# Pair products of a recommendation model in quarters, with low pairs first in the odd half tiles

### What is the reference?

```python
dense_out = mlp(dense, [bw0, bw1, bw2])            # 13 -> 512 -> 256 -> 128, relu
sparse_embeds = emb_tables[arange(26)[None, :], sparse]      # 26 tables of 12500 x 128
features = concatenate([dense_out[:, None, :], sparse_embeds], axis=1)   # 512 x 27 x 128
inter = einsum('bnd,bmd->bnm', features, features)
interacted = inter[:, triu_rows, triu_cols]        # 351 pairs
out = mlp(concatenate([dense_out, interacted], axis=-1), [tw0, tw1, tw2, tw3, tw4])
                                                   # 479 -> 1024 -> 1024 -> 512 -> 256 -> 1, relu
```

### Which lines change?

Pair products come in 4 chunks of a half tile in place of 2, and the order puts long products between them. All odd half tiles, not only half tile 1, make their low pairs (14 columns) and high pairs (12 columns) in two sets of matmuls, the low ones before the last features have come. The last slot's layout is changed so that a high copy takes 4 instructions in place of 5; the moves of low pairs are 6 and are all issued by SyncE. Stage X is done in two parts. The weight pieces 12 to 16 and the wide row are loaded after half tile 1's X; layer 2's pieces now come ahead of layer 3's. The first gathers wait for the indices of 4 gathers only. The features are cut 4, 3, 4, 2 in place of 4, 4, 4, 1. Three dense products (ZD) and the split of weight pieces move from ahead of tile 0 to within it.

```diff
 LOW_J = [12, 9, 6, 3]
-LAST_SLOT, LAST_ROWS = 16, 2
+LAST_SLOT = 17
-LOW_MOVES = 5
+LOW_MOVES = 6
-GCHUNK = GROUPS // 2
+GCHUNKS = 4
+GCHUNK = GROUPS // GCHUNKS
-F_FROM = [0, 4, 8, 12, 13]
+F_FROM = [0, 4, 7, 11, 13]
-SPLIT = (1,)
+SPLIT = (1, 3, 5, 7)
-PIECE_LAYER = [0] * 4 + [1] * 8 + [3] + [2] * 4
+PIECE_LAYER = [0] * 4 + [1] * 8 + [2] * 4 + [3]
...
-             ("D0", 0), *w(6), ("F", 0, 2), ("DS",), *cast(7), *w(7), ("F", 0, 3), *cast(8), *w(8), *gram("G", 0),
-             *cast(9, 10), ("EL", 0), ("F", 1, 0), ("EX", 0, 0), ("EX", 0, 1), *w(9), ("D0", 1), ("F", 1, 1),
-             *w(10), *cast(11), *gram("GL", 1), ("EL", 1), *w(11), *zd(1, 0), ("F", 1, 2), *zd(2, 0), ("F", 1, 3),
-             ("X", 0), *zd(1, 1), *gram("GH", 1), *cast(12), ("EX", 1, 0), ("EX", 1, 1), *zd(3, 0),
-             ("M", 0, 0, 0, 0, 1), ("M", 0, 0, 1, 0, 1), ("X", 1), *zd(2, 1), *zd(3, 1), *cast(13)]
+             *w(6), ("F", 0, 2), *cast(7), ("F", 0, 3), *cast(8), *gram("G", 0), ("EL", 0), ("D0", 1), *w(7), ("DS",), *cast(9),
+             ("F", 1, 0), *w(8), ("EX", 0, 0), ("EX", 0, 1), *cast(10), ("F", 1, 1), *gram("GL", 1), ("EL", 1), *zd(1, 0), *w(9),
+             ("M", 0, 0, 0, 0, 1), ("F", 1, 2), ("F", 1, 3), ("X", 0), *gram("GH", 1), ("EX", 1, 0), ("EX", 1, 1),
+             ("M", 0, 0, 1, 0, 1), *zd(2, 0), ("X", 1), *zd(1, 1), *w(10), *cast(11)]
...
-        elif more:
-            order += f(0, 2) + f(0, 3) + m(1, 0, 0, 2) + turn(0, 1) + lo(0, 1) + [("Y", k - 1)] + m(1, 0, 2, 4)
-            order += g("G", 0) + e("EL", 0) + m(1, 1, 0, 4) + e("EX", 0, 0) + e("EX", 0, 1) + d(1) + f(1, 0) + f(1, 1)
-            order += m(1, 0, 4, 8) + z(1, 0) + m(1, 1, 4, 6) + turn(1, 0) + e("X", 0) + lo(1, 0) + f(1, 2)
-            order += m(1, 1, 6, 7) + f(1, 3) + m(1, 1, 7, 8) + z(1, 1) + g("G", 1) + m(2, 0, 0, 1) + e("EL", 1) + turn(1, 1)
-            order += lo(1, 1) + e("LM", 1) + m(2, 0, 1, 4) + e("EX", 1, 0) + e("EX", 1, 1) + m(2, 0, 4, 8)
+        if more:
+            order += first(*f(0, 0), *f(0, 1)) + before(("Y", k - 1), *f(0, 1)) + m(1, 0, 0, 2) + turn(0, 1)
+            order += first(*cast(12)) + lo(0, 1) + first(*d(0)) + m(1, 0, 2, 4) + first(*zd(2, 1), *m(1, 1, 0, 1)) + f(0, 2)
+            order += first(*cast(13)) + before(*m(1, 1, 0, 1)) + m(1, 1, 1, 2) + f(0, 3) + first(*w(12)) + m(1, 1, 2, 3) + g("G", 0, 0, 2)
+            order += m(1, 1, 3, 4) + g("G", 0, 2) + first(*zd(3, 0), *w(13), *zd(3, 1)) + e("EL", 0)
+            order += e("EX", 0, 0) + e("EX", 0, 1) + d(1) + first(*cast(14)) + m(1, 0, 4, 8) + z(1, 0) + first(*w(14))
+            order += f(1, 0) + m(1, 1, 4, 5) + f(1, 1) + m(1, 1, 5, 6) + turn(1, 0) + lo(1, 0) + first(*cast(15))
+            order += g("GL", 1, 0, 2) + m(1, 1, 6, 7) + g("GL", 1, 2) + m(1, 1, 7, 8) + e("EL", 1) + z(1, 1) + e("X", 0) + first(("R", 15, 0))
+            order += f(1, 2) + m(2, 0, 0, 2) + turn(1, 1) + f(1, 3) + lo(1, 1) + first(("R", 15, 1), *cast(16)) + m(2, 0, 2, 3)
+            order += g("GH", 1, 0, 2) + m(2, 0, 3, 4)
+            order += g("GH", 1, 2) + e("EX", 1, 0) + e("EX", 1, 1) + m(2, 0, 4, 8) + ahead(0) + e("X", 1) + z(2, 0) + first(*w(16))
...
-            sp.wait_ge(idx_step, 3)
-            sp.wait_ge(bottom_out, 8)
-            for p in range(EARLY_PIECES, PIECES):
-                load_piece(sp, p)
...
                 if s == 1:
-                    sp.dma_start(wide[:, :], wide_row.partition_broadcast(P)).then_inc(wide_loaded, 16)
+                    sp.wait_ge(x_split, 2 * X_PARTS)
+                    for p in range(EARLY_PIECES, PIECES):
+                        load_piece(sp, p)
+                        if p == EARLY_PIECES + 1:
+                            sp.dma_start(wide[:, :], wide_row.partition_broadcast(P)).then_inc(wide_loaded, 16)
...
             for q in range(4):
                 j = HIGH - 1 + SETS_T * q
-                rows = min(SLOTS - LOW_ROWS[q], NUM_SPARSE)
-                for t0, t1, r in (((0, 2, LAST_SLOT), (2, 3, LAST_SLOT + LAST_ROWS)) if q == 0 else
-                                  ((0, SETS_T, rows),)):
-                    at = X[32 * q:32 * q + r, t0:t1, SUB * (s % 2) + b:SUB * (s % 2) + SUB:4]
-                    last = copy(at, pairs(m, b)[0:r, j + t0:j + t1])
+                r = HIGH + SETS_T * q + SETS_T - 1
+                at = X[32 * q:32 * q + r, :, SUB * (s % 2) + b:SUB * (s % 2) + SUB:4]
+                last = copy(at, pairs(m, b)[0:r, j:j + SETS_T])
```

More of the change, by code:

```diff
@@ L29 @@
 PAIRS = NUM_SPARSE // 2
+FIRST_ROWS = 4
 FEATURES = 1 + NUM_SPARSE
@@ L35 @@
 SETS_T = 3
+X_PARTS = 2
 LOW_ROWS = [14, 11, 8, 5]
 LOW_J = [12, 9, 6, 3]
-LAST_SLOT, LAST_ROWS = 16, 2
+LAST_SLOT = 17
 NLOW = HIGH - 1
-LOW_MOVES = 5
-SP_MOVES = 3
+LOW_MOVES = 6
 GROUPS = SUB // 4
-GCHUNK = GROUPS // 2
+GCHUNKS = 4
+GCHUNK = GROUPS // GCHUNKS
 GBUFS = 2
-F_FROM = [0, 4, 8, 12, 13]
+F_FROM = [0, 4, 7, 11, 13]
 FJOBS = len(F_FROM) - 1
 F_LOW = 2
-SPLIT = (1,)
+SPLIT = (1, 3, 5, 7)
 RING = 19
@@ L82, in w, with gram @@
         return [("W" if p < VIA_PSUM else "R", p, n) for p in pieces for n in range(2)]
-    def gram(kind, s):
-        return [(kind, s, c) for c in range(2)]
+    def gram(kind, s, a=0, b=GCHUNKS):
+        return [(kind, s, c) for c in range(a, b)]
     def zd(k, n):
@@ L90, in stages @@
     order = [("BT",), ("B0", 0), ("B0", 1), ("B0", 2), ("B0", 3), ("B1", 0, 0, 2), *cast(0), *w(0), ("B1", 0, 2, 4),
-             *cast(1, 2), *w(1), ("G2", 0), ("B1", 1, 0, 2), *w(2), *cast(3), ("B1", 1, 2, 4), *w(3),
-             *cast(4), ("G2", 1), ("F", 0, 0), *w(4), ("B2", 0, 1), *cast(5), ("F", 0, 1), *w(5), ("B2", 1, 2), *cast(6), ("BD",),
-             ("D0", 0), *w(6), ("F", 0, 2), ("DS",), *cast(7), *w(7), ("F", 0, 3), *cast(8), *w(8), *gram("G", 0),
-             *cast(9, 10), ("EL", 0), ("F", 1, 0), ("EX", 0, 0), ("EX", 0, 1), *w(9), ("D0", 1), ("F", 1, 1),
-             *w(10), *cast(11), *gram("GL", 1), ("EL", 1), *w(11), *zd(1, 0), ("F", 1, 2), *zd(2, 0), ("F", 1, 3),
-             ("X", 0), *zd(1, 1), *gram("GH", 1), *cast(12), ("EX", 1, 0), ("EX", 1, 1), *zd(3, 0),
-             ("M", 0, 0, 0, 0, 1), ("M", 0, 0, 1, 0, 1), ("X", 1), *zd(2, 1), *zd(3, 1), *cast(13)]
+             *cast(1, 2), *w(1), ("G2", 0), ("B1", 1, 0, 2), *w(2), *cast(3), ("B1", 1, 2, 4), *w(3), *cast(4), ("G2", 1),
+             ("F", 0, 0), *w(4), ("B2", 0, 1), *cast(5), ("F", 0, 1), *w(5), ("B2", 1, 2), *cast(6), ("BD",), ("D0", 0),
+             *w(6), ("F", 0, 2), *cast(7), ("F", 0, 3), *cast(8), *gram("G", 0), ("EL", 0), ("D0", 1), *w(7), ("DS",), *cast(9),
+             ("F", 1, 0), *w(8), ("EX", 0, 0), ("EX", 0, 1), *cast(10), ("F", 1, 1), *gram("GL", 1), ("EL", 1), *zd(1, 0), *w(9),
+             ("M", 0, 0, 0, 0, 1), ("F", 1, 2), ("F", 1, 3), ("X", 0), *gram("GH", 1), ("EX", 1, 0), ("EX", 1, 1),
+             ("M", 0, 0, 1, 0, 1), *zd(2, 0), ("X", 1), *zd(1, 1), *w(10), *cast(11)]
     for k in range(TILES):
@@ L115, in d, with g @@
             return [("D0", 2 * k + 2 + s)] if more else []
-        def g(kind, s):
-            return gram(kind, 2 * k + 2 + s) if more else []
+        def g(kind, s, a=0, b=GCHUNKS):
+            return gram(kind, 2 * k + 2 + s, a, b) if more else []
         def e(kind, s, *part):
@@ L124, in before, with first, ahead @@
             return list(stages) if k > 0 else []
+        def first(*stages):
+            return list(stages) if k == 0 else []
+        def ahead(j):
+            return [("F", 2 * k + 4, j)] if k + 2 < TILES else []
         more = k + 1 < TILES
-        order += m(0, 0, 1, 4) + (f(0, 1) if k == 1 else []) + z(0, 0) + before(("A", k - 1, 2, 0), ("L", k - 1, 2, 0)) + m(0, 1, 1, 3)
+        order += m(0, 0, 1, 4) + z(0, 0) + first(*w(11)) + before(("A", k - 1, 2, 0), ("L", k - 1, 2, 0)) + m(0, 1, 1, 3)
@@ L128, in stages @@
         order += turn(0, 0) + m(0, 1, 3, 4) + lo(0, 0) + z(0, 1) + before(("M3", k - 1))
[L129 to L136, removed]
-        elif more:
-            order += f(0, 2) + f(0, 3) + m(1, 0, 0, 2) + turn(0, 1) + lo(0, 1) + [("Y", k - 1)] + m(1, 0, 2, 4)
-            order += g("G", 0) + e("EL", 0) + m(1, 1, 0, 4) + e("EX", 0, 0) + e("EX", 0, 1) + d(1) + f(1, 0) + f(1, 1)
-            order += m(1, 0, 4, 8) + z(1, 0) + m(1, 1, 4, 6) + turn(1, 0) + e("X", 0) + lo(1, 0) + f(1, 2)
-            order += m(1, 1, 6, 7) + f(1, 3) + m(1, 1, 7, 8) + z(1, 1) + g("G", 1) + m(2, 0, 0, 1) + e("EL", 1) + turn(1, 1)
-            order += lo(1, 1) + e("LM", 1) + m(2, 0, 1, 4) + e("EX", 1, 0) + e("EX", 1, 1) + m(2, 0, 4, 8)
-            order += ([("F", 2 * k + 4, 0), ("F", 2 * k + 4, 1)] if k + 2 < TILES else []) + e("X", 1) + z(2, 0)
@@ L144, in stages @@
         else:
-            order += m(1, 0, 0, 2) + turn(0, 1) + lo(0, 1) + [("Y", k - 1)] + m(1, 0, 2, 4) + m(1, 1, 0, 1)
+            order += [("Y", k - 1)] + m(1, 0, 0, 2) + turn(0, 1) + lo(0, 1) + m(1, 0, 2, 4) + m(1, 1, 0, 1)
             order += m(1, 0, 4, 8) + z(1, 0) + m(1, 1, 1, 4) + turn(1, 0) + lo(1, 0) + m(1, 1, 4, 8) + z(1, 1)
```

(54 more changed lines are left out.)

### What did one profiled run look like?

One profiled execution on the slowest core, in us unless ns is written; L12 is line 12 of the kernel. 1 busy time (PEld: TensorE's weight loads), 2 busy tenths in 40 slices (PEclk: granted clock), 3 DMA queues, 4 the chain that ended last, 5 costly groups with the idle time before them and its releaser, 6 DMA issues.

```text
span 178.8 us, 4614 instructions
## 1 busy us (share of the span) xinstructions
PE 160.0 (89%) x1846; PEld 124.3 (70%) x1846; DVE 91.3 (51%) x233; ACT 74.9 (42%) x170; POOL 101.3 (57%) x112
## 2 busy tenths in 40 slices
PE   0899958399699899975999999999999999999994
PEld 0445625167578687764797787889778887888983
DVE  3324786955445779465153634735363564432322
ACT  2666585756423764425032632632263361111100
POOL 4777777777777777777777777777772000000000
PEclk9999999859879999999699999999999999999999
DMA  3999999933821222223222322322231000000000
GB/s 81 318 379 390 389 329 294 339 86 62 291 59 47 44 58 54 55 56 60 50 56 50 64 55 54 63 50 57 50 66 34 4 7 4 0 0 0 4 0 0
DMA packets 9554, 18.14 MB, mean 101 GB/s; under 512 B 3863, under 2 KB 5143, under 8 KB 9406
## 3 DMA queue, kind: packets, MB, share of 16 engines
q1 hardware_dynamic: 5840, 10.98, 17.5%
q0 software_dynamic: 3328, 6.82, 17.0%
q10 hardware_dynamic: 366, 0.05, 0.2%
HBM read 17.60 MB, written 0.00 MB: 98 GB/s over the span
## 4 chain that ended last, share of the span: by engine, by line
PE 73%; POOL 10%; issue 8%; DMA 5%; DVE 3%; DVEq 0%
PE psO L493 47%; POOL emb L412 10%; PE psG L464 7%; PE psT L441 5%; PE psT L515 5%; DMA emb<-in_tables,rows 4%; PE psT L504 3%; PE psT L565 3%; PE psT L555 1%; DVE X L642 1%; DMA sp_idx<-in_sparse 1%; DVE z L748 0%; PE psT L582 0%; DVE low L627 0%; DVE psT L766 0%
## 5 line engine op out<-in xcount | busy, mean ns | idle before, releaser
L412 POOL DMA_INDIRECT emb<-in_tables,rows x104 | 100.1, 963 | 33.0 <-issue 30.2
L493 PE MATMUL psO<-whi,hhi 128*128 128x512 f32 (+1 forms) x104 | 41.7, 401 | 0.0
L493 PE MATMUL psO<-whi,hlo 128*128 128x512 f32 (+1 forms) x104 | 39.0, 375 | 0.0
L493 PE MATMUL psO<-wlo,hhi 128*128 128x512 f32 (+1 forms) x104 | 38.9, 374 | 0.0
L820 ACT ACTIVATE hhi<-psT 128x512 fp32r<-128x512 f32 (+1 forms) x21 | 12.1, 578 | 46.2 <-PE psT L515 46.2
L754 DVE SCALAR_TENSOR_TENSOR hlo<-psT,hhi 128x512 fp32r<-128x512 f32 (+1 forms) x21 | 14.0, 666 | 23.8 <-ACT hhi L820 23.7
L493 PEld LDWEIGHTS psO<-whi,hlo 128*128 128x128 f32 x104 | 19.6, 188 | 3.7
L493 PEld LDWEIGHTS psO<-whi,hhi 128*128 128x128 f32 x104 | 19.6, 189 | 3.3 <-issue 0.3
L493 PEld LDWEIGHTS psO<-wlo,hhi 128*128 128x128 f32 x104 | 19.7, 189 | 2.5
L613 ACT COPY FT<-psT 128x512 f32<-128x512 f32 x24 | 14.6, 626 | 16.0 <-PE psT L441 15.9
L684 DVE TENSOR_TENSOR wlo<-raw,psT 128x512 fp32r<-128x512 f32 x24 | 15.3, 683 | 10.8 <-PE psT L555 10.7
(11 more groups left out here) (78 smaller groups left out, 178.1 us busy)
## 6 DMA issues: line engine op xcount, KB each, us to landing
raw<-in_tw SPq DMA_DIRECT2D x17, 512.0 KB, 9.9
emb<-in_tables,rows POOLq DMA_INDIRECT x104, 3.0
wide<-in_wide_row SPq DMA_DIRECT2D x1, 1024.0 KB, 4.7
b<-in_bw SPq DMA_DIRECT2D x1, 512.0 KB, 3.5
b<-in_bw SPq DMA_DIRECT2D x1, 128.0 KB, 3.5
X<-low SPq DMA_DIRECT2D x8, 10.5 KB
X<-low SPq DMA_DIRECT2D x8, 8.2 KB
X<-low SPq DMA_DIRECT2D x8, 6.0 KB
```

The lines of the kernel that those rows point to most:

```text
L412: nc.gpsimd.indirect_dma_start(out=emb[:, n % RING, :], out_offset=None, in_=tables, in_offset=bass.IndirectOffsetOnAxis(ap=rows[:, n:n + ...
L493: last = nc.tensor.matmul(ps, a, b, start=(t == first_kt(k, layer) and i == 0), stop=(last_t and i == 2))
```

### How long did it take before?

| what | value |
|---|---|
| measured time, median of 3 | 180.17 us |
| the profiled execution's own time | 180.88 us |
| its span | 178.8 us |
| mean granted TensorE clock | 0.962 |
| busy: PE, PEld, DVE, ACT, POOL | 160.0, 124.3, 91.3, 74.9, 101.3 us |
| chain that ended last: PE, POOL, issue, DMA, DVE | 73%, 10%, 8%, 5%, 3% |
| small matmuls of pair products (L464) | 1152, 15.2 us busy |
| high copies (L642) on ACT and on DVE | 80 and 80, 219 and 215 ns each |
| weight pieces, 512 KB each | 17 |
| gather of 128 embedding rows, issue to landing, median | 3.0 us |
| last tile's layer 0 begins (timeline) | 148.5 us |

### Faster or slower?

The kernel now needs 4.8% more time.

The changed kernel took 188.36 us (median of 4 runs, 186.66 to 189.57) against 179.81 us (median of 4, 177.65 to 180.34) for the kernel before. The ratio is 1.048, with a 95% interval of 1.040 to 1.057: it is slower by 8.6 us, where 4.9 us less were forecast. Both profiled executions had the same mean granted clock (0.964 after, 0.962 before), so their spans, 187.8 and 178.8 us, can be set side by side; each was slower than the median of its kernel.

A forecast was written before the change was run, and what follows sets the result against it. TensorE was taken as the bound, busy 160.0 of 178.8 us. Terms 3.4 + 2.06 + 1.4 + 3 - 3.9 gave about 6 us, GpSimd capped it at 5.5, and 4.9 was taken: 175.3 us, range 172.0 to 179.3.

The forecast's parts named there:

- Quarters between long products should remove most of the 3.4 us: In the pair products, where TensorE runs dry of instructions for 3.4 us: quarters between long products remove most of it.
- three extra sets at 1.29 us, 3.9 us in all: In the pair products of three more half tiles: second sets of 128 small matmuls add 3.9 us on TensorE.
- The 3 us at the start: Before tile 0: later weight loads land half tile 1's rows sooner, three dense products leave, less clock is lost; 3 us.
- Tile 1's product with X no longer waits 2.06 us: At tile 1's input: making low pairs first lets their moves run under the high pairs, removing the 2.06 us wait.
- the slow clock behind it: Behind tile 1's 2.06 us wait: the clock granted at 0.66 for 4 us goes too, worth 1.4 us.
- The fewer high copies: In the copies of high pairs: fewer of them act off the path, with no gain counted.
- the bound of 143 us for the last tile's start: At the last tile: GpSimd's gathers let it start at 143 us or later, against 148.5 before; at most 5.5 us won.
- the way to slower that the forecast named: Late loads slow the gathers, the clock falls while TensorE waits, the extra 3.9 us stay unpaid: about 183 us.

### Why was the prediction wrong?

The forecast was 175.3 us and faster; the kernel took 188.36 us and was slower by 4.8% (4.0 to 5.7%).

**The main cause.** The odd half tiles 3, 5 and 7 make their pairs in two sets of small matmuls in place of one, which adds 384 small matmuls, and these cost far more than forecast. In the two profiled executions, counted from each small matmul's start to TensorE's next start, the small matmuls of tiles 0 to 2 held TensorE for 11.0 us before and 18.5 us after. That is 7.5 of the 9.0 us by which the spans differ: 4.7 us are the extra matmuls at their average pace of 12 ns, and 2.8 us are longer stops among them (3.9 us in place of 1.15).

Further runs bear this out. Leaving out 288 of the 384 extra matmuls, with every wait kept, gave back 4.8 of the 8.6 us (188.36 to 183.61 us). Leaving out 360, together with the repair of one wait at the start, gave 180.65 us, 1.5% above the kernel before in place of 4.8%. The split alone, put into the kernel before with the second set right behind the first, took it from 178.84 to 192.64 us, 13.8 us or 4.6 us for each extra set (11.6 us in its fastest execution). Six long matmuls of about a set's TensorE time (1.54 us) at the same three places took only 3.8 us in all. In the trace of the split alone TensorE stops for 1.5 to 2.4 us inside the second set, and behind the first stop the granted clock is 0.50 for 4 us, so that long matmuls start 0.43 us apart in place of 0.23.

**What the stops are.** They fall into runs of small matmuls in which nothing is waited for, or right behind one. TensorE's instructions come by DMA, in blocks of code. The ten kept traces have 26 such stops of 0.5 us or more, and by the start and length of the code packets each of them ended 1.2 to 1.6 us after a block had landed. The code came in 15 blocks before and in 18 after, three more for three more sets; a set is 128 matmuls and 128 weight loads, 256 instructions. The Trainium skill, "Runtime: NRT & Kernel Launch", section "Instruction fetch mechanics", says that an engine's instructions are refilled in blocks of 16 KiB, 256 instructions, while it runs, and that crossing such a block is mostly hidden. The trace agrees on the size: 0.29 MB in 18 blocks is 16 KB each. It does not agree here on the hiding, as waits of 1.4 to 2.4 us stand behind such blocks, and the measurement decides. No run moved the blocks by themselves, so that their arrival ends the stops rests on these times; that more small matmuls cost more than long ones of the same TensorE time was tried.

**The step that failed first: "Quarters between long products should remove most of the 3.4 us."** The waits for issue in the pair products, 3.4 us before, were 7.1 us after, with 2.0 us more in front of a long product. Without the 3.11 us that ScalarE caused, 7.1 + 2.0 - 3.1 = 6.0 us are left where about none was expected. The forecast took the cause to be that the jobs run dry of instructions. The traces bear that out for 2.9 of the 3.4 us, the stops of 1.75 and 1.15 us; the third, 0.5 us, stood ahead of a run with no code block near it. But the change then added a third to the small matmuls (1152 to 1536). With each job in one piece the kernel took 186.66 us, not more than with quarters, so no help from them was seen.

**The step that was mis-sized: three extra sets at 1.29 us, 3.9 us in all.** 1.29 us was the fastest set of the kernel before; another of its sets with no stop took 2.06 us. At the average pace the three sets are 4.7 us, and with the stops that came with them 7.5 us. The run that left out three quarters of them gave back 4.8 us, which is 6.4 us for the whole by proportion. With the sets back to back, the split alone measured 13.8 us; in the changed kernel it is cheaper, probably because long products stand between the pieces and take time in few instructions.

**The 3 us at the start were counted on one side only.** The wait for embedding rows did go, from 2.7 us to nothing. But tile 0 began its X products only 0.55 us sooner. A new wait of 3.11 us stood before the low pairs of half tile 1, because ScalarE had eight high copies and a cast (3.05 us) ahead of the feature copy; with the copy first the kernel took 186.02 us, 2.3 us less. Nor was less clock lost in the profiled executions: from 44 to 48 us it was granted at 0.60 in place of 0.97, and from 48 to 52 us at 0.54 in place of 0.60, around and behind a stop of 2.13 us. And three dense products, nine long matmuls at about 0.23 us, 2.1 us in sum, were counted as saved at the start although tile 0 pays for them again. When the extra sets and the wait of 3.11 us are nearly taken out, 2.0 to 2.6 us stay, about as much as those products cost; that they are the reason was not tried.

**What came as forecast.** Tile 1's product with X no longer waits 2.06 us, and the slow clock behind it is gone (0.66 before, 1.00 after, in the same stretch). The fewer high copies took 15.2 us on ScalarE in place of 15.6, so nothing was to be won by them, as forecast. GpSimd's gathers kept their pace; the bound of 143 us for the last tile's start never mattered, since it began at 157.57 us. Of the way to slower that the forecast named, the extra matmuls stayed unpaid as it said, but the late loads were not to blame: with the early loads back the kernel took 187.57 us.

**What stays open.** The changed kernel with its split undone took 187.35 us. That run made losses of its own: waits of 2.2 and 1.2 us for feature copies behind serial moves, 1.8 and 0.8 us before two products with X, and a stretch of 4 us at a granted clock of 0.59. Its small matmuls held TensorE for 9.0 us against 18.5 us, but it neither clears nor charges the rest of the change. Whether quarters cost or are free was not resolved: 186.66 against 188.36 us, with overlapping intervals.

### What carries over to other kernels?

Price a run of small matmuls by its instructions and by all the runs of its kind in the trace, not by its columns or by the fastest run. Where a trace shows "issue" waits inside runs of small matmuls, more of them can cost a multiple: a set that took 1.29 us at its fastest cost 2.5 us in the changed kernel (7.5 / 3) and 4.6 us right behind another. When work is moved out of a stage, put it on the bill of the stage where it lands. When an edit moves a copy in a shared order, read what the copying engine has ahead of it, since the profile may call that wait "issue".

### What did the runs show of the hardware that was not expected?

- 128 small matmuls with 26 columns took 1.29 us at their fastest and 2.06 us at another place, and 64 with 12 or 14 columns 0.7 us: narrower matmuls saved nothing.
- In one run of 256 small matmuls TensorE took 191 at 15 ns each and then stopped for 1.48 us.
- Each of the 26 stops of 0.5 us or more inside or right behind a run of small matmuls, in ten traces, ended 1.2 to 1.6 us after a 16 KB block of code had landed.
- One stop of 2.44 us went with a fall to 1.2 GHz (granted clock 0.50) which held for about 5 us behind it and cost a further 2.4 us: 12 long matmuls at 0.43 us in place of 0.23.
